# Attention regrouped from steps of two head groups to blocks of four, with four column tiles for the context product

### What is the reference?

```python
q = q * cos_pos + _rotate_half_interleaved(q) * sin_pos   # first attention, 512 tokens
...
scores = jnp.einsum('bhqd,bhkd->bhqk', q, k) / jnp.sqrt(jnp.asarray(HD, hidden_states.dtype))
probs = jax.nn.softmax(scores, axis=-1)
ctx = jnp.einsum('bhqk,bhkd->bhqd', probs, v)
...
for lvl in range(LEVELS):          # second attention: 512, 256, 128 and 64 tokens
    x = query[:, ::2 ** lvl, :]
    outs.append(_mha(x, in_proj_w[lvl], in_proj_b[lvl], out_w[lvl], out_b[lvl]))
current = outs[-1]
for lvl in range(LEVELS - 2, -1, -1):
    current = _upsample_linear(current, fine.shape[1]) @ up_w[lvl].T + up_b[lvl] + outs[lvl]
```

### Which lines change?

The unit of work becomes a block: the same quad and 128 keys for all four groups. The context product of a block goes into four column tiles of one bank, 256 columns in each of two beats; a beat also issues the scores of one pair of the next block and the maxima's scores of one pair, six blocks ahead. The maxima's scores, the turned maxima and the averages take three banks in rotation, and the context sums have one bank in place of two. ScalarE gets the maxima and the queries in one copy over 128 partitions, since TensorE first computes the queries again into the turned maxima's bank, two products for each quad of the turn. Products that keep TensorE busy are added: two of bf16 in most beats before the first context product, and one of zeros a block while six more blocks remain. 16 blocks make the first attention, 22 the second.

```diff
+PAIRS = 2
...
-LAG = 3
...
+EARLY_FILLERS = 2
+BODY_FILLERS = 1
+SCORES, PEAKS, CONTEXT = 0, 4, 7
+PEAK_BANKS = 3
...
+    def take(self, signal, count):
+        n = len(self.uses)
+        if n < PEAK_BANKS:
+            self.eng.wait_ge(self.ready.sem, self.ready.at(self.found))
+        else:
+            before, number = self.uses[n - PEAK_BANKS]
+            self.eng.wait_ge(before.sem, before.at(number))
+        self.uses.append((signal, count))
+        return PEAKS + n % PEAK_BANKS
...
-        per_step = min(BANK // level.seq, QUADS * level.tiles)
-        blocks = [(quad, t) for quad in range(QUADS) for t in range(level.tiles)]
-        by_quad = max(level.tiles, per_step)
-        for first in range(0, len(blocks), by_quad):
-            for pair in range(2):
...
+        per_block = min(BANK // level.seq, QUADS * level.tiles)
+        pieces = [(quad, t) for quad in range(QUADS) for t in range(level.tiles)]
+        own = []
+        for n in range(0, len(pieces), per_block):
+            own.append(Tiles(len(blocks) + len(own), level, pieces[n:n + per_block], next(s for s in level_sums if pieces[n][0] in s.quads)))
+        blocks += own
...
+        in_turn = max(1, min(BANK // level.seq, QUADS) * len(own) // QUADS)
+        for n in range(0, len(own), in_turn):
+            peaks.append(Peaks(len(peaks), own[n:n + in_turn]))
...
+    split_in = {g.last.number - AHEAD: g for g in peaks}
...
+                    for i, (quad, t) in enumerate(some):
+                        for half in range(2):
+                            group = 2 * pair + half
+                            number = 4 * b + group
+                            if i == 0:
+                                peak_bank[number] = ring.take(sig("peak_found"), number + 1)
+                            rows = slice(group * ROWS, (group + 1) * ROWS)
+                            last = pe.matmul(ps[0:level.tile, peak_bank[number], i * level.seq:(i + 1) * level.seq], level.queries[rows, quad, level.at(t)],
                                              level.keys[rows, quad, :], start=(i == 0), stop=True, skip_group_check=True)
-                        last.then_inc(sig("peak_scores").sem, 1)
-                def peaks_turned(g, slot):
+                            if i == len(some) - 1:
+                                last.then_inc(sig("peak_scores").sem, 1)
...
+                def queries_again(g):
+                    level = g.level
+                    bank = turn_banks[g.number] = ring.take(sig("peak_rows"), g.number + 1)
+                    for i, quad in enumerate(g.quads):
+                        to = ps[:, bank, i * level.seq:(i + 1) * level.seq]
+                        pe.matmul(to, k.picks[:, 0, quad, 0, :], level.bundle.high[:, 0, level.columns], start=(i == 0), stop=False, skip_group_check=True)
+                        pe.matmul(to, k.picks[:, 0, quad, 1, :], level.bundle.low[:, 0, level.columns], start=False, stop=False, skip_group_check=True)
+                def peaks_turned(g):
                     level = g.level
                     pe.wait_ge(sig("peaks_split").sem, sig("peaks_split").at(g.number + 1))
...
+                def context(b, part):
+                    level, own, pieces = blocks[b].level, blocks[b].sums, blocks[b].pieces
+                    if part == 0:
+                        if blocks[b] is own.first:
+                            pe.wait_ge(sig("bank_kept").sem, sig("bank_kept").at(own.number))
+                        pe.wait_ge(sig("probs").sem, sig("probs").at(2 * b + 2))
+                    if len(pieces) == 1:
+                        some, cut = pieces, slice(part * level.seq // 2, (part + 1) * level.seq // 2)
+                    else:
+                        half = len(pieces) // 2
+                        some, cut = pieces[part * half:(part + 1) * half], slice(0, level.seq)
+                    for quad, t in some:
+                        i, at = pieces.index((quad, t)), quad // 2 * level.seq if level.in_one else 0
+                        for pair in range(PAIRS):
+                            for half in range(2):
+                                group = 2 * pair + half
+                                values = level.spread[0:level.tile, t, quad * P + group * ROWS:quad * P + (group + 1) * ROWS]
+                                last = pe.matmul(ps[group * ROWS:(group + 1) * ROWS, CONTEXT, at + cut.start:at + cut.stop], values,
+                                                 probs[0:level.tile, (2 * b + pair) % RINGS, half, i * level.seq + cut.start:i * level.seq + cut.stop],
+                                                 start=(blocks[b] is own.first and part == 0 and i == 0), stop=True, skip_group_check=True)
+                    if part == 1:
+                        for _ in range(BODY_FILLERS * BANK // (2 * level.seq) if b + AHEAD < total else 0):
+                            last = pe.matmul(ps[:, CONTEXT, 0:2 * level.seq if level.in_one else BANK], k.blank[:, 0:P], k.blank[:, 0:2 * level.seq if level.in_one else BANK], start=False, stop=True, skip_group_check=True)
+                        last.then_inc(sig("context_sums").sem, 1)
...
+                peak_scores(0, 0)
                 for slot in slots:
-                    if 0 <= slot + LAG < total:
-                        scores(slot + LAG)
-                    for batch in batches_in[slot]:
-                        peak_scores(*batch)
+                    found = slot + AHEAD
+                    if 0 <= slot + 1 < total:
+                        scores(slot + 1, 0)
+                    if found < total:
+                        peak_scores(found, 1)
+                    if slot < 0 and slot not in late_picks:
+                        k.keep_warm(pe, ps[:, CONTEXT, :], EARLY_FILLERS)
                     for pick in late_picks.get(slot, ()):
                         picked(pick)
-                    for g in turned_in[slot]:
-                        peaks_turned(g, slot)
+                    if slot == total - 1:
+                        pe.wait_ge(sig("probs").sem, sig("probs").at(2 * total - 1))
+                        pe.wait_ge(sig("bank_kept").sem, sig("bank_kept").at(sums[-1].number))
+                        averaged(levels[-1], ps[:, SCORES, :], ps[:, SCORES + 1, :], (0,))
+                    if slot >= 0:
+                        context(slot, 0)
+                    if 0 <= slot + 1 < total:
+                        scores(slot + 1, 1)
+                    if found + 1 < total:
+                        peak_scores(found + 1, 0)
+                    if slot < 0:
+                        k.keep_warm(pe, ps[:, CONTEXT, :], EARLY_FILLERS)
+                    else:
+                        context(slot, 1)
+                    if slot in split_in:
+                        queries_again(split_in[slot])
+                        peaks_turned(split_in[slot])
                     if slot in averaged_in:
                         level = averaged_in[slot]
...
+                        bank = averaged_banks[level.n] = ring.take(sig("normed"), level.n + 1)
...
-                def peak_rows_kept(g, slot):
+                def peak_rows_kept(g):
                     act.wait_ge(sig("peaks_turned").sem, sig("peaks_turned").at(g.number + 1))
-                    quads, _ = g.cut()
-                    for group in g.groups:
-                        rows = slice(group * ROWS, group * ROWS + PEAK_ROWS)
-                        of = ps[rows, turn_bank(slot), 0:len(g.quads) * g.level.seq].rearrange("p (q n) -> p q n", n=g.level.seq)
-                        last = act.activation(g.level.queries[rows, quads, :], of, ACT.Copy)
-                    last.then_inc(sig("peak_rows").sem, 1)
-                def exponentials(step):
-                    act.wait_ge(sig("context_sums").sem, sig("context_sums").at(step + 1 - RINGS))
+                    of = ps[:, turn_banks[g.number], 0:len(g.quads) * g.level.seq].rearrange("p (q n) -> p q n", n=g.level.seq)
...
+                def exponentials(b, pair):
+                    step = 2 * b + pair
+                    act.wait_ge(sig("context_sums").sem, sig("context_sums").at((step - RINGS) // 2 + 1))
                     act.wait_ge(sig("scores").sem, sig("scores").at(step + 1))
-                    at, used = SCORES + step % 2 * 2, steps[step].used
-                    tile = steps[step].level.tile
...
                 for slot in slots:
+                    if 0 <= slot + 1 < total:
+                        exponentials(slot + 1, 0)
                     for pick in late_picks.get(slot, ()):
                         if pick.by_act:
                             keep(pick)
-                    if slot - 1 in last_of_bank:
-                        kept(last_of_bank[slot - 1])
-                    if 0 <= slot + RINGS < total and slot >= 0:
-                        exponentials(slot + RINGS)
-                    for g in turned_in.get(slot + 1, ()):
-                        peak_rows_kept(g, slot + 1)
```

(81 more changed lines are left out.)

123 lines of the change are left out of this document (47 added, 76 removed).

### What did one profiled run look like?

The page is one execution under the profiler, slowest core; times in us unless marked ns, Lnnn a source line. Parts: engine busy times, 40 slices in busy tenths (PEclk is TensorE's granted clock), DMA queues, the critical chain, the costliest instruction groups (busy, mean ns, idle before and its releaser), DMA issues. The chain is left out here.

```text
span 541.6 us, 6499 instructions; the slowest of 8 cores (535.1 to 541.6 us)
## 1 busy us (share of the span) xinstructions
PE 465.1 (86%) x2140; PEld 277.6 (51%) x2143; DVE 328.1 (61%) x629; ACT 289.9 (54%) x480; POOL 169.2 (31%) x150
## 2 busy tenths in 40 slices
PE   5797698889999979998887999999877989758886
PEld 3585476545333325685565643433244667335585
DVE  3864689456677414785355477663245998774565
ACT  2838356523567735555354676666344556334554
POOL 5413399430000001684200000000044999360264
PEclk9899799985699998999895599999988999987999
DMA  6900151100000000521000000000084672100064
GB/s 185 279 0 0 56 141 40 41 0 0 1 0 2 0 0 2 162 74 64 30 1 1 1 1 0 1 0 2 0 230 140 155 103 54 63 1 1 13 101 74
DMA packets 13825, 27.33 MB, mean 50 GB/s; under 512 B 1840, under 2 KB 4664, under 8 KB 13664
## 3 DMA queue, kind: packets, MB, share of 16 engines
q1 hardware_dynamic: 13792, 26.91, 19.4%
HBM read 26.69 MB, written 0.22 MB: 50 GB/s over the span
## 5 line engine op out<-in xcount | busy, mean ns | idle before, releaser
L1376 DVE TENSOR_REDUCE peak<-ps 128x1 f32<-128x512 f32 (+3 forms) x152 | 96.8, 678 | 58.9 <-PE ps L1119 58.9
L540 POOL TENSOR_TENSOR hl<-hw,hh 128x512 fp32r<-128x512 f32 (+1 forms) x76 | 105.1, 1402 | 51.7 <-ACT hh L442 51.7
L1287 ACT ACTIVATE probs<-ps 128x1024 f32<-128x1024 f32 (+1 forms) x76 | 76.4, 1011 | 40.6 <-PE ps L1153 39.8
L1172 PE MATMUL ps<-probs,spread 128*32 128x512 f32 (+3 forms) x384 | 83.1, 538 | 1.4 <-issue 1.3
L442 ACT ACTIVATE hh<-hw 128x512 fp32r<-128x512 f32 (+1 forms) x80 | 45.6, 570 | 51.8 <-DVE hw L505 50.7
L276 POOL TENSOR_TENSOR w_lo<-raw_weights,w_hi 128x768 fp32r<-128x768 f32 x13 | 23.8, 1841 | 155.9 <-DVE w_hi L263 154.7
L505 DVE TENSOR_TENSOR hw<-hw,row_ring 128x512 f32<-128x512 f32 (+1 forms) x60 | 58.2, 971 | 8.8 <-DMA row_ring<-expert_rows 7.0
L1119 PE MATMUL ps<-keys,queries 32*128 32x512 f32 (+3 forms) x192 | 55.6, 469 | 3.6 <-DVE peak L1376 3.6
L493 DVE TENSOR_TENSOR hw<-sg,u_ps 128x512 f32<-128x512 f32 (+1 forms) x80 | 48.2, 607 | 10.2 <-PE u_ps L376 5.8
L422 ACT ACTIVATE sg<-g_ps 128x512 f32<-128x512 f32 (+1 forms) x80 | 42.1, 528 | 11.4 <-PE g_ps L376 10.7
L1153 PEld LDWEIGHTS ps<-queries,keys 32*128 32x128 f32 (+1 forms) x192 | 18.4, 209 | 56.4 <-issue 34.9
(11 more groups left out here) (293 smaller groups left out, 778.2 us busy)
## 6 DMA issues: line engine op xcount, KB each, us to landing
row_ring<-expert_rows SPq DMA_DIRECT2D x37, 256.0 KB, 4.9
raw_weights<-in_mlp SPq DMA_DIRECT2D x20, 384.0 KB, 9.2
row_ring<-expert_rows SPq DMA_DIRECT2D x17, 128.0 KB, 5.9
mats_levels<-in_mats_levels SPq DMA_DIRECT2D x1, 1216.0 KB, 5.8
mats_mixing<-in_mats_mixing SPq DMA_DIRECT2D x1, 832.0 KB, 4.2
mats_first<-in_mats_first SPq DMA_DIRECT2D x1, 768.0 KB, 5.8
row_ring<-expert_rows SPq DMA_DIRECT2D x3, 192.0 KB, 4.5
picked_bf<-in_picks SPq DMA_DIRECT2D x1, 512.0 KB, 11.6
```

The source lines that it names most:

```text
L540: pool.tensor_tensor(hl[:, slot, :], hw[:, slot, :], hh[:, slot, :].bitcast(F32), ALU.subtract).then_inc(sig("h_lo").sem, 1)
L1172: last = pe.matmul(ps[group * ROWS:(group + 1) * ROWS, CONTEXT + bank.number % 2, at:at + level.seq], values, probs[0:level.tile, step % R ...
L1287: act.activation(probs[0:tile, step % RINGS, :, 0:used], ps[0:tile, at:at + 2, 0:used], ACT.Exp, scale=SOFTMAX_SCALE).then_inc(sig("probs" ...
L1376: dve.tensor_reduce(to, of, AX.X, ALU.max).then_inc(sig("peak_found").sem, 1)
```

### What were the times without the change?

| | us |
|---|---|
| median of 3 runs | 545.62 |
| profiled execution, its own time | 543.39 |
| its slowest core, span | 541.6 |
| span of all cores | 535.1 to 541.6 |
| TensorE busy in that span | 465.1 (86%) |
| VectorE busy | 328.1 (61%) |
| ScalarE busy | 289.9 (54%) |
| maxima L1376, VectorE, 152 instructions | 96.8 |
| exponentials L1287, ScalarE, 76 instructions | 76.4 |
| context products L1172, TensorE, 384 instructions | 83.1 |
| mean granted TensorE clock of the eight cores | 0.921 to 0.938 |

### Did it help?

New time over old: 0.9535, so faster.

The changed kernel takes 522.31 us (median of 4 runs, 518.27 to 528.5) against 546.16 us for the kernel before on the same chip: a ratio of 0.9535, 95% interval 0.9437 to 0.9634, or some 24 us less. Its profiled execution took 518.27 us; the spans of its cores are 505.5 to 516.5 us, where they were 535.1 to 541.6.

The account below looks back on a forecast made before the run. TensorE's order of work set the attentions' pace, and VectorE would bind after the change. Savings of 17.4 us (blocks with maxima), 5.4 (last blocks) and about 5 (stretch ahead) sum to 28: 545.6 to about 518 us, between 505 and 534.

Parts of the forecast that it names:

- Four tiles run together and shorten the context product: In the attentions' blocks: context products need about 1.05 us once, not twice, taking some 0.9 us off TensorE's 3.72.
- VectorE then binds: In 26 blocks with maxima: VectorE's maxima and splitting take 2.7 us, a block about 3.05; 17.4 us less in all.
- The last blocks take 2.35 us: Last 12 blocks, without maxima: from twice 1.40 us to some 2.35, held by two exponentials and the scores; 5.4 us less.
- The stretch ahead of the second attention's body saves 5 us: Before its first context product, now 25 us: three rotating banks and fillers that hold the clock save about 5.
- The third bank was credited with part of that 5 us only: Ahead of the second attention's first context product: three banks in rotation, together with fillers, save about 5 us.
- Sum: 28 us forecast: Whole kernel: blocks with maxima, last blocks and the second attention's stretch ahead save 28 us, 545.6 to about 518.
- The strongest way to a slower kernel, the clock: Both bodies at the lower clock: about 4.7 us a block, 38 blocks some 30 us more, near 570; slower had chance 0.09.

### Why was the prediction right in its total, and which steps missed?

The main cause: with four column tiles for the context product and a third rotating bank for the maxima, a block of four head groups (work for 128 keys) takes 2.63 us at the full clock where it took 3.72, the turning of the maxima counted in both: TensorE spends less on the product, and VectorE takes maxima one behind the other without waiting for TensorE. The two attention bodies, from the first to the last context product, fell from 56.9 and 88.7 us to 40.0 and 64.4, some 6 us of it by the clock (estimate). With tiles and bank both taken back a block took 3.66 us, so these two are 1.03 of the 1.09 us. The kernel went from 546.2 to 522.3 us (ratio 0.9535, 0.9437 to 0.9634). Both parts are needed. With only two column tiles together a block took 3.10 us and the kernel 540.0, with only two rotating banks 3.22 and 558.0. In the kernel's total the gain was partly given back ahead of the bodies. The forecast was 518 us, 505 to 534.

- **Four tiles run together and shorten the context product: right.** The step to doubt, which no row of before showed, held: eight instructions of 256 columns in four tiles last 0.64 us where four of 512 columns in two tiles lasted 1.05, for the same work. A page of the Trainium skill, TensorEngine Tiling (Array Packing), gives up to four times the rate for a dimension of 32 or less (Overview, Theoretical Speedup); the trace shows the step from two tiles to four, 0.98 us to 0.57 from the start of the context product to the next product on TensorE. The whole of it is not gained: with the tiles taken back a block takes 2.84 us, 0.44 more, and not 0.82, because with four tiles VectorE becomes the limit (without the turn, in both numbers).
- **VectorE then binds: right, but the block was mis-sized.** The forecast was 3.05 us a block with maxima, against 3.72 before, a number that held half a turn a block; with its share of a turn a block takes 2.63. Two terms were off. VectorE's four maxima take 2.4 us and not 2.58, since six of them back to back last 3.68 us, 0.61 each, where two with a wait ahead of them last 1.29. And splitting and turning the maxima, the repeated queries and the hand-overs between the engines, for which 0.47 us a block was put down, take 0.23: with three banks and one beat's work always issued ahead, a half block (a beat) takes 1.20 us, VectorE's own pace, and a turn costs about 0.9 us once in four blocks. The Trainium skill, TensorEngine Tiling (Array Packing), says that after a fourfold TensorE the copy out of PSUM may become the bottleneck (Performance Considerations, PSUM Bottleneck). The trace agrees in kind: what binds is VectorE's reading of the maxima's scores out of PSUM.
- **The last blocks take 2.35 us: near.** They take 2.25, two exponentials and 0.22 us of wait, where they took 2.80. It is the tiles alone: with two tiles they take 2.82, with two banks 2.25.
- **The stretch ahead of the second attention's body saves 5 us: wrong, sign included.** The two stretches grew by 4.7 and 5.9 us. The lead of the maxima is six in both kernels, but it counts blocks now and counted steps before, so 26 and 27 maxima reductions stand ahead of the first context product of the two attentions where 19 and 20 stood (core 0), seven more in each. The prediction read the same constant and did not see that its unit had changed. It also gave the products that fill TensorE ahead of the bodies a saving there: without them the two stretches were 1.9 us shorter and 0.7 longer, and the kernel took 521.9 us, the same within its spread. More time went by at half clock without them (the first body took 41.3 to 47.7 us and the second 68.1), so if they save, it is in the bodies. Ahead of them, at half clock, they are 1.0 us of a half block of 1.7. A smaller lead is no cure: with the maxima five blocks ahead in place of six the first stretch was 2.5 us shorter and the body 2.4 longer, because the scores then wait 0.69 us for the copy of the turned maxima, and the kernel took 530.7 us.
- **The third bank was credited with part of that 5 us only: wrong.** Taking it back adds 4.9 us to the first body at the full clock and lengthens the stretches ahead by 3.9 and 9.3 us, and the clock falls in what follows. Within this order, where the turned maxima use the same banks, it is worth more to the kernel than the two further tiles.
- **Sum: 28 us forecast, 24 measured, by errors that cancel: in part luck.** The bodies gave 41.2 us (medians of the cores), not 23, of which a block shorter by 1.09 and not 0.67 us in 26 blocks is 11 more, and the clock in the bodies and maxima moved ahead of them most of the rest; the stretches ahead took 10.6, not minus 5; and the slowest core had more time at half clock than the median one, which took some 5 us of the sum of 30.6.
- **The strongest way to a slower kernel, the clock: it did not happen here, but it is real.** The forecast named both bodies at half clock, 4.7 us a block and near 570 us. By its own numbers that is more: 26 blocks from 3.72 to 4.7 us and 12 from 2.80 are some 48 us, not 30. In the changed kernel the bodies ran at half clock for 14 us at most. Without the filling products ahead two cores ran four blocks wholly at half and took 3.95 us for each, so 4.7 was too high. With two banks two cores ran the whole first body at half and took 66.6 us, where four at the full clock took 44.9; with five blocks ahead six cores had 37.5 us at half in the second body and took 81.9 us where two took 67.7.

The order of work by itself (blocks, beats, the longer lead, the queries computed again) gives nearly nothing a block and nothing in the kernel: with both tiles and bank taken back a block took 3.66 us in place of 3.72, and the kernel 567.5 us, where the kernel before took 550.3 on that chip, since the stretches ahead were 24.3 us longer than before. Whether a third bank and four tiles on the old order and lead would do better was not tried, and what decides how long a core stays at half clock stays open: in the second attention of the changed kernel one core had 30.6 us of it ahead of the body and the seven others 17.1 to 20.5, with the same program.

### What carries over to other kernels?

When one engine hands work to another through a few banks, price both: the time an engine gains counts only down to the pace of the other, and a bank more may be worth as much as the faster product (here 558.0 us without it and 540.0 without the tiles). When a loop's unit changes, every constant that counts in it changes its meaning, the lead first; a longer lead moves work ahead of the loop, where less runs beside it. A rate averaged over a period with a rare step in it (the turn here) is compared over whole periods only: with tiles and bank taken back a block without a turn took 3.33 us, which against 3.72 with a share of it looks like a gain of the order and is none. Compare stages at equal clock, core by core, before believing a difference of a few us in the whole.

### What did the runs show of the hardware?

- In the changed kernel independent maxima of 512 float32 columns from PSUM started 0.60 us apart when the next input was ready, though one is recorded at 0.68: six in 3.68 us. That is what let VectorE carry the block at 2.4 us.
- A TensorE that the records show as busy all the time was not granted the full clock by that. With two banks, core 1 was busy 65.00 of 65.00 us at a granted clock of 0.50; 334 of its 356 instructions there were products of 32 rows or 32 columns. The Trainium skill, TensorE: Matmul & The Clock Gate (Part 1: The HAM clock gate), says that the throttled state is the default and that activity releases it; this core's records are busy throughout and it stayed at the lower level, and the measurement decides.
- Once low, the clock cost about a third of the time spent at it in the stretches ahead: with the changed kernel the first attention's took 22.4, 23.5 and 25.4 us on cores with 13.7, 17.1 and 23.1 us at half clock. With five blocks ahead it cost more: the second attention's stretch took 18.0 us on two cores that ran it at the full clock and 26.7 on six with 20.5 us at half.
